# A diagonal product for the residual, split integers, and a last sample in two halves

## What was changed

- fc1 multiplies by the integers themselves (w1f becomes fc1_q - 128 in F32R); hT is split into a high part x1h and a remainder x1l, both F32R, and each product is two matmuls that add up in PSUM. The column scales move into Silu's activation. The load and multiplication by s1 go.
- add_z goes. A diagonal of the ratio per token (ident times rs_1) is built by POOL (samples 0, 3, 5, 7) or ACT (1, 2, 4, 6), and turn_z adds diagonal times normalised input in PSUM. Statistics and addition read PSUM instead of the SBUF tile.
- The last sample of the last stage is handled as parts 7 and 8 of two token groups each, from peak_h to the store.
- The bank tables and the four lists of calls, from about the eighteenth of the 32 block steps on, are in a new order, with some calls on another engine (all copy_q on ACT, rescale_h(0) on DVE, and others).

```diff
+        def part(n):
+            return (n, 0, C) if n < NB - 1 else (NB - 1, (n - NB + 1) * 2, (n - NB + 1) * 2 + 2)
...
-            sp.dma_start(s1_sb[:], s1.partition_broadcast(P)).then_inc(s["ffn_in"], 16)
...
                     ins = pool.tensor_scalar(w1f[:], q1_sb[:], -128.0, None, ALU.add)
-                    ins = pool.tensor_tensor(w1f[:], w1f[:], s1_sb[:], ALU.mult)
...
+            def split_h(n):
...
+                pool.tensor_copy(x1h[n % 2][:], hT[n % 2][:]).then_inc(s["hh_ready"], 1)
+            def rest_h(n, **by):          # on POOL (3, 5, 6, 7) or DVE (0, 1, 2, 4)
...
+                pool.tensor_tensor(x1l[n % 2][:], hT[n % 2][:], x1h[n % 2][:].bitcast(F32), ALU.subtract)\
+                    .then_inc(s["hl_ready"], 1)
+            def diagonal(n, **by):        # POOL
...
+                pool.tensor_tensor(tok(rr[n % 2]), ident[:].unsqueeze(1).broadcast_to([P, C, P]), over(rs_1[:, n, :]),
+                                   ALU.mult).then_inc(s["dg_done"], 1)
+            def diagonal(n, **by):        # ACT
...
+                for c in range(C):
+                    last = act.activation(rr[n % 2][:, c * P:(c + 1) * P], ident[:], ACT.Identity, scale=rs_1[:, n, c:c + 1])
...
-                act.activation(y[n % 2][:, k, :], bank[B_F[n][k]][:], ACT.Silu, bias=vec_sb[:, 2 + k:3 + k])\
+                act.activation(y[n % 2][:, k, :], bank[B_F[n][k]][:], ACT.Silu, bias=vec_sb[:, 2 + k:3 + k],
+                               scale=vec_sb[:, 8 + k:9 + k])\
...
             def fc1(n, k, **by):
-                    pe.wait_ge(s["hT_ready"], n + 1)
+                    pe.wait_ge(s["hl_ready"], n + 1)
...
-                pe.matmul(bank[B_F[n][k]][:], w1f[:, k * P:(k + 1) * P], hT[n % 2][:], start=True, stop=True)\
-                  .then_inc(s["h1_done"], 1)
+                w = w1f[:, k * P:(k + 1) * P]
+                pe.matmul(bank[B_F[n][k]][:], w, x1h[n % 2][:], start=True, stop=False)
+                pe.matmul(bank[B_F[n][k]][:], w, x1l[n % 2][:], start=False, stop=True).then_inc(s["h1_done"], 1)
...
             def turn_z(n, **by):
+                pe.wait_ge(s["dg_done"], n + 1)
-                turn_centered(bank[B_Y[n]], zT[n % 2], s["z_turned"])
+                for c in range(C):
+                    o = slice(c * P, (c + 1) * P)
+                    pe.matmul(bank[B_Y[n]][:, o], zT[n % 2][:, o], cmat[:], start=True, stop=False)
+                    last = pe.matmul(bank[B_Y[n]][:, o], rr[n % 2][:, o], row(xT, n)[:, o], start=False, stop=True)
...
             def down_o(n, **by):
-                for c in range(C):
+                m, a, b = part(n)
+                for c in range(a, b):
...
-            def add_z(n):
-                scaled_sum(n, rr[n % 2], row(xT, n), rs_1, bank[B_Y[n]], "rr_done")
...
-                stats(n, rr[n % 2], std, mvd, "std_ready")
+                stats(n, bank[B_Y[n]], std, mvd, "std_ready")
...
-                scaled_sum(n, row(res, n), rr[n % 2], rsd, row(res, n), "d_added")
+                scaled_sum(n, row(res, n), bank[B_Y[n]], rsd, row(res, n), "d_added")
...
             def peak_h(n):
-                dve.wait_ge(s["hb_done"], n * C + C)
+                m, a, b = part(n)
+                dve.wait_ge(s["hb_done"], m * C + b)
...
-            (vector) gated(7, 3); peak_h(7); scales_h(7); invert_h(7); divide_h(7); magic_h(7); round_h(7); lift_h(7)
-            rescale_h(7, hq_done=7); add_o(2, res_whole=3); ...
+            (vector) gated(7, 0); lift_h(6); gated(7, 1); add_o(3, res_whole=3); gated(7, 2); peak_h(7); gated(7, 3)
+            scales_h(7); invert_h(7); divide_h(7); peak_h(8); magic_h(7); scales_h(8); invert_h(8); round_h(7)
+            divide_h(8); lift_h(7); magic_h(8); rescale_h(7, hq_done=7); round_h(8); lift_h(8); rescale_h(8)
...
-            (tensor) turn_hq(7, 2, t_ready=22); down_o(7, t_ready=24)
+            (tensor) turn_hq(7, 0, t_ready=20); turn_hq(7, 1, o_added=4); turn_hq(7, 2, t_ready=22); turn_hq(8, 0, t_ready=23)
+            turn_hq(8, 1, t_ready=24); turn_hq(8, 2, t_ready=25); down_o(7, o_added=5); down_o(8, o_added=7)
```

More of the change, by code:

```diff
@@ L39, with sandwich @@
 LAST = STEPS - NB
[L40 to L58, removed]
+B_A = (4, 6, 4, 7, 7, 6, 1, 2)
+B_H = (6, 6, 0, 2, 0, 2, 3, 6)
+B_F = ((5, 6, 5, 6), (1, 7, 5, 7), (0, 7, 0, 1), (2, 6, 4, 1), (3, 6, 6, 0), (5, 5, 0, 4), (6, 4, 5, 3), (5, 4, 2, 0))
+B_Z = (1, 2, 7, 0, 0, 1, 2, 0)
+B_Y = (1, 2, 2, 0, 1, 1, 3, 6)
+B_E = (0, 1, 1, 6, 2, 7, 0, 3)
+B_R = (0, 5, 1, 6, 5, 7, 7, 3)
+B_I = (6, 1, 6, 0, 3, 4, 0, 2)
+B_S = (3, 6, 7, 0, 1, 4, 1, 7)
+B_Q = (2, 5, 5, 3, 6, 1, 0, 6)
+B_G = ((2, 1, 5, 1), (4, 1, 2, 7), (2, 6, 1, 0), (3, 5, 1, 5), (4, 5, 6, 3), (1, 5, 2, 4), (0, 2, 7, 2), (6, 6, 1, 6))
+B_U = ((3, 4, 2, 3), (6, 7, 0, 1), (5, 7, 3, 5), (5, 3, 2, 6), (5, 7, 1, 5), (0, 6, 5, 2), (5, 3, 4, 1), (4, 2, 3, 4))
+B_T = ((6, 3, 4), (6, 7, 0), (3, 2, 0), (5, 7, 1), (1, 1, 0), (1, 6, 7), (3, 4, 3), (4, 5, 4), (5, 4, 5))
+B_O = (4, 4, 3, 5, 0, 1, 3, 0, 3)
+B_W = (4, 5, 6)
+B_V = 5
+def sandwich(nc, x, wa, wo, w1, w2, vb, wri, vecs, q1, q2, s2, wgu, wd, out):
     with ExitStack() as ctx:
@@ L212, in spread, with hidden, per_block @@
             return t[:, 0:blocks].unsqueeze(2).broadcast_to([P, blocks, QB])
+        def part(n):
+            return (n, 0, C) if n < NB - 1 else (NB - 1, (n - NB + 1) * 2, (n - NB + 1) * 2 + 2)
+        def hidden(t, n):
+            _, a, b = part(n)
+            return t[:, a * INNER:b * INNER]
+        def per_block(t, n):
+            _, a, b = part(n)
+            return t[:, a * HB:b * HB]
         def vec(n, col):
@@ L260, in _ @@
                 sp.dma_start(wos, wo[i]).then_inc(s["wo_in"], 16)
[L262 to L265, removed]
+            for n in range(NB + 1):
+                m, a, b = part(n)
+                sp.wait_ge(s["o_added"], n + 1)
+                sp.dma_start(out[m, a * P:b * P].rearrange("(c p) d -> p c d", p=P),
+                             tok(row(res, m))[:, a:b, :]).then_inc(s["out_sent"], 16)
+            sp.wait_ge(s["out_sent"], 16 * (NB + 1))
         @block.gpsimd
@@ L433, in inv_o @@
                 pool.wait_ge(s["sqo_done"], n + 1)
-                rsqrt(veo[:, n, :], rso[:, n, :], *mean_sq(n, acco, mvo, summed), EPS).then_inc(s["rso_ready"], 1)
+                m, a, b = part(n)
+                src, scale = mean_sq(m, acco, mvo, summed)
+                step(pool.tensor_scalar(veo[:, m, a:b], src[:, a:b], scale, EPS, ALU.mult, ALU.add))
+                pool.tensor_tensor(rso[:, m, a:b], veo[:, m, a:b], nhalf[:, 0:b - a], ALU.pow).then_inc(s["rso_ready"], 1)
+            def split_h(n):
+                pool.wait_ge(s["hT_ready"], n + 1)
+                if n < 2:
+                    pool.wait_ge(s["h_done"], (STEPS - 1 + n) * K)
+                else:
+                    pool.wait_ge(s["h1_done"], (n - 1) * K)
+                pool.tensor_copy(x1h[n % 2][:], hT[n % 2][:]).then_inc(s["hh_ready"], 1)
+            def rest_h(n, **by):
+                pool.wait_ge(s["hh_ready"], n + 1)
+                after(pool, by)
+                pool.tensor_tensor(x1l[n % 2][:], hT[n % 2][:], x1h[n % 2][:].bitcast(F32), ALU.subtract)\
+                    .then_inc(s["hl_ready"], 1)
+            def diagonal(n, **by):
+                pool.wait_ge(s["ratio_done"], n + 1)
+                need(pool, "z_turned", n - 1)
+                after(pool, by)
+                pool.tensor_tensor(tok(rr[n % 2]), ident[:].unsqueeze(1).broadcast_to([P, C, P]), over(rs_1[:, n, :]),
+                                   ALU.mult).then_inc(s["dg_done"], 1)
             def over(ap):
@@ L486, in rescale_h @@
             def rescale_h(n, **by):
-                p = n % 2
+                m, a, b = part(n)
+                p, blocks = m % 2, (b - a) * HB
                 pool.wait_ge(s["hs_done"], n + 1)
                 after(pool, by)
-                pool.tensor_tensor(blocked(hb[p], C * HB), blocked(qx[p], C * HB), spread(scl[p], C * HB), ALU.mult)\
+                pool.tensor_tensor(blocked(hidden(hb[p], n), blocks), blocked(hidden(qx[p], n), blocks),
+                                   spread(per_block(scl[p], n), blocks), ALU.mult)\
@@ L499, in _ @@
[L499 to L503, removed]
@@ new lines, in _ @@
+            inv1(29); sum2(26); round1(28); inv2(26); round1(29); inv_a(0, VAR); sum2(27); sum1(30); inv_a(1, VAR)
+            inv2(27); inv1(30); sum1(31); gain_h(0, SUM); sum2(28); round1(30); inv1(31); inv_a(2, SUM); inv2(28)
+            ratio_h(0, SUM); split_h(0); round1(31); sum2(29); inv_a(3, VAR); gain_h(1, VAR); ratio_h(1, VAR)
+            gain_h(2, SUM); center_h(2, hp_done=2); inv2(29); split_h(1); inv_a(4, SUM); split_h(2); sum2(30)
+            gain_h(3, SUM); diagonal(0); gain_h(4, VAR); inv2(30); ratio_h(2, SUM); sum2(31); inv_a(5, VAR)
@@ new lines, in _ @@
+            split_h(3); inv_d(0, VAR); rest_h(3, hl_ready=3); ratio_h(3, SUM); inv_2(0, VAR); gain_h(5, SUM)
```

(132 more changed lines are left out.)

364 lines of the change are left out of this document (162 added, 202 removed).

## The computation

```python
def _L0_ffn_ref(x, ...):          # integer weights, F = 512
    residual = x
    h = (x - mu) * rsqrt(var + EPS) * ln_gamma + ln_beta
    y = silu(h @ ((fc1_q - 128.0) * fc1_scales) + fc1_bias)
    z = y @ ((fc2_q - 128.0) * fc2_scales) + fc2_bias
    return residual + 0.5 * z

def _L1_ffn_ref(x, w_gate, w_up, w_down):   # I = 352
    h = silu(fp4_linear(x, w_gate)) * fp4_linear(x, w_up)
    return fp4_linear(h, w_down)   # fp4_linear quantises its input in blocks of 16
...
x = x + _layernorm(_L0_ffn_ref(_layernorm(x), ...))
x = x + _layernorm(_L1_attn_ref(_layernorm(x), ...))
x = x + _layernorm(_L1_ffn_ref(_layernorm(x), ...))
```

## The kernel as it stood

| what | value |
| --- | --- |
| median of 3 runs | 631.24 us (630.68 to 632.88) |
| the profiled execution: its own time, its span | 632.63 us, 630.8 us |
| PE busy | 573.4 us (91%) |
| DVE busy | 526.5 us (83%) |
| ACT busy | 519.0 us (82%) |
| POOL busy | 384.5 us (61%) |
| mean granted TensorE clock | 0.968 |

### Profiler output for the unedited kernel

One profiled execution on the slowest core, in us unless ns is written; L12 is line 12 of the kernel. 1 busy time (PEld: TensorE's weight loads), 2 busy tenths in 40 slices (PEclk: granted clock), 3 DMA queues, 4 the chain that ended last, 5 costly groups with the idle time before them and its releaser, 6 DMA issues.

```text
span 630.8 us, 8557 instructions
## 1 busy us (share of the span) xinstructions
PE 573.4 (91%) x2315; PEld 349.4 (55%) x2315; DVE 526.5 (83%) x1657; ACT 519.0 (82%) x1046; POOL 384.5 (61%) x461
## 2 busy tenths in 40 slices
PE   4689999999999999999999999999999977667984
PEld 2246656655655655556655566656555545345674
DVE  7886878778678678889889777769999999999994
ACT  3879899899899899998899996679999999942342
POOL 6434654743753753988735758777786947542466
PEclk9889999999999999999999999999999997798996
DMA  9200000010000010000000000000000000000003
GB/s 266 74 1 2 1 20 1 1 30 1 0 22 0 2 30 1 0 6 1 2 0 1 1 2 1 1 0 2 2 0 2 1 2 0 17 2 17 1 1 100
DMA packets 13103, 9.63 MB, mean 15 GB/s; under 512 B 960, under 2 KB 11648, under 8 KB 13056
## 3 DMA queue, kind: packets, MB, share of 16 engines
q1 hardware_dynamic: 13056, 9.09, 5.0%
HBM read 6.99 MB, written 2.10 MB: 14 GB/s over the span
## 4 chain that ended last, share of the span: by engine, by line
PE 59%; DVE 23%; ACT 7%; POOL 6%; issue 4%; DMA 1%; POOLq 0%; SPq 0%; DVEq 0%; ACTq 0%
PE bank L966 14%; PE bank L903 8%; PE bank L921 4%; PE bank L955 4%; PE bank L957 4%; PE bank L956 4%; PE bank L938 4%; PE bank L1062 3%; PE bank L931 3%; PE bank L926 3%; PE bank L1071 3%; PE bank L1041 2%; DVE res L1246 2%; DVE qx L1563 2%; DVE rT L1630 1%
## 5 line engine op out<-in xcount | busy, mean ns | idle before, releaser
L955 PE MATMUL bank<-x1h,w1h 128*128 128x512 f32 x128 | 85.0, 664 | 2.5 <-DVE x1l L1395 1.6
L333 POOL TENSOR_SCALAR ve<-mv 128x4 f32<-128x4 f32 x32 | 18.1, 564 | 100.7 <-DVE mv L1382 100.4
L966 PE MATMUL bank<-rT,iT 128*128 128x512 f32 x128 | 65.4, 593 | 0.0
L966 PE MATMUL bank<-hS,iT 128*128 128x512 f32 x128 | 65.4, 593 | 0.0
L1125 PE MATMUL bank<-wguT,xT 128*128 128x352 f32 x128 | 50.0, 528 | 11.4 <-ACT xT L811 7.3
L1362 DVE BATCH_NORM_STATS2 st<-bank 128x6 f32<-128x128 f32 x128 | 28.4, 284 | 31.6 <-PE bank L903 31.6
L574 ACT ACTIVATE hS<-bank,vb_sb 128x512 f32<-128x512 f32 x64 | 43.8, 687 | 13.0 <-PE bank L957 12.7
L957 PE MATMUL bank<-x1h,w1l 128*128 128x512 f32 x128 | 50.6, 396 | 0.0
L956 PE MATMUL bank<-x1l,w1h 128*128 128x512 f32 x128 | 50.3, 393 | 0.0
L574 ACT ACTIVATE rT<-bank,vb_sb 128x512 f32<-128x512 f32 x64 | 44.0, 688 | 4.9 <-PE bank L957 4.8
L1125 PEld LDWEIGHTS bank<-wguT,xT 128*128 128x128 f32 x128 | 26.0, 219 | 27.4 <-ACT xT L811 8.8
(11 more groups left out here) (256 smaller groups left out, 1808.4 us busy)
## 6 DMA issues: line engine op xcount, KB each, us to landing
res<-in_x SPq DMA_DIRECT2D x8, 256.0 KB, 4.7
iT<-in_w SPq DMA_DIRECT2D x8, 256.0 KB, 2.8
out_x<-res SPq DMA_DIRECT2D x8, 256.0 KB, 2.3
iT<-in_wa SPq DMA_DIRECT2D x4, 193.5 KB, 3.1
q_sb<-in_q SPq DMA_DIRECT2D x2, 256.0 KB, 5.1
s_sb<-in_s SPq DMA_DIRECT2D x2, 256.0 KB, 5.6
iT<-in_wo SPq DMA_DIRECT2D x4, 64.0 KB, 1.9
wgu_sb<-in_wgu SPq DMA_DIRECT2D x2, 128.0 KB, 5.2
```

Of the source, the lines that this page charges most:

```text
L955: pe.matmul(bank[c % 2][:], hi, x1h[n % 2][:], start=True, stop=False)
L966: mm = pe.matmul(bank[2][:], w2s[n // NB % 2][:, c * P:(c + 1) * P], hq4[c][:], start=(c == 0), stop=(c == K - 1))
```

## A guess before measuring

The prediction took PE as full up to 490 us, DVE and ACT at 95 to 98% from 460 to 550 us, then a mostly DVE chain with a serial end; 631.2 - 4 (middle) - 4 (tail) = 623 us, range 614 to 632.

## Measured

The kernel needs nearly the same time, 0.42% more.

The changed kernel takes 634.63 us (median of 9 runs, 631.88 to 636.49) against 630.68 us for the kernel before beside it; the ratio is 1.0042, with a 95% interval of 1.0026 to 1.0057. The forecast was 623 us, range 614 to 632. The profiled execution took 634.63 us, its span is 632.8 us.

The account below looks back on a forecast made before the run.

Parts of the forecast that it names:

- 4 us for the middle: Integer FFN pass, eight samples: of PE's 6.7 us gain only 4 us counted for the end, all three engines being nearly full.
- PE gains 6.7 us, of which 4 us reach the end.: Integer FFN pass: 32 split products give back 13.8 us, 32 diagonal products take 7.1 us; 4 us counted for the end.
- POOL has a quarter of its time free and takes 15 us.: Integer FFN pass: POOL gains eight copies, four subtractions, four diagonals, some 15 us, with about a quarter of its time free.
- the rival: POOL becomes the wait ahead of first products and turns, about 1 us per sample, ending at 634 us; slower had chance 0.15.
- DVE loses 10.9 us and takes 2.5.: Integer FFN pass: DVE loses 32 additions of 0.342 us, 10.9 us, and takes half the subtractions, about 2.5 us.
- the sentence that other work changes engines: Elementwise work: the orders hand other work between engines, which eats part of DVE's gain; no size given.
- The tail gives 4 us.: After the last quantisation: half a sample shrinks the steps by about 1.0, 2.7, 0.5, 0.5 us; DVE adds 0.7; 4 us less.
- The 2.7 us from 24 matmuls becoming 12: Tail: with half a sample at the end, the 24 matmuls (5.34 us) shrink by about 2.7 us.
- not 0.7: Tail: DVE's six steps grow by some 0.7 us in fixed cost when the last sample is halved.
- ACT takes 4.5 us more.: Elementwise work: ACT gains 16 diagonals of about 0.28 us, 4.5 us.

## Looking back

### Why the prediction was wrong

The forecast was 8 us faster, and the kernel came out 0.42% slower. The main cause: DVE sets the end, and its list got longer, not shorter. From 490 to 615 us DVE is 98% busy in both kernels, and at 490 us the changed kernel has 134.5 us of DVE work left where the kernel before had 129.7. Over the whole span DVE is busy 531.9 us where it was 526.5. In the six traced kernels with the new orders DVE idles 8.3 to 9.2 us after 490 us, and the span follows the rest: 627.0 us with 128.2 us of DVE work left, 641.6 us with 143.1.

As far as the runs separate it, what lengthened the list is the new orders with their moved calls, more than the split. By the ratios of the runs, the halves alone took 1.1 us off the kernel before; the new orders, the moved calls and the scales in Silu, with the additions still on DVE, then cost 12.6 us and made DVE 8.0 us busier; the diagonal in place of the additions gave back 11.9 us; the split on top cost 3.0 us. In sum that is the 0.42%, 2.6 us, that the change lost. The forecast's failed step is the balance behind its 4 us for the middle: DVE was to lose 10.9 us and take 2.5, and the moved calls stood in it without a number. Measured, DVE's busy time rose by 5.4 us.

- *PE gains 6.7 us, of which 4 us reach the end.* The price was nearly right, 0.40 us back for each first product and 0.88 us a sample for the diagonals, 5.8 us net. The step from it to the end failed: the 4 us assumed that DVE, ACT and POOL would let that relief through. With PE lighter the chain between 424 and 462 us moved to POOL. The split as a whole, on the kernel with the diagonal, is a loss: taking it out made the kernel 3.0 us faster (631.49 us), although the first products cost PE 12.8 us more. Without the diagonal it made no difference (643.62 and 643.71 us).
- *POOL has a quarter of its time free and takes 15 us.* This failed too, and the rival was named: POOL, in order, as the wait ahead of each product. Leaving out its copies and subtractions, 10.5 us, and the products' wait for them made the changed kernel 6.4 us faster (628.66 us). That the rival's 634 us was nearly what was measured is in part luck: it let POOL eat both gains, and the larger loss, the moved calls, was not in it. A free share over 30 us did not help a list in which roots of 1.0 us each stand between a sample's copies and its products.
- *DVE loses 10.9 us and takes 2.5.* The 10.9 was count times mean duration; four additions in a row overlap and take 1.1 us, so 8.9 us of busy time. Then the sentence that other work changes engines, which eats part of the gain, was not worked out from the lists. DVE took 20 more statistics (6.2 us with their joins), three evictions (2.4 us), eight scalings (1.7 us), the 2.9 us of subtractions and 3.3 us more of time lost to POOL. It gave away 12 other statistics (3.7 us with their joins) and two evictions (1.5 us). With the 8.9 us of additions gone that is 2.4 us more; the rest of the 5.4 us, the last sample's steps in halves among it, was not followed call by call. Leaving out the subtractions alone made the changed kernel 4.2 us faster (630.37 us).
- *The tail gives 4 us.* With the halves alone the kernel before gained 1.1 us (1.7 us between the two traces). The transposes and copies gave 1.6 us and the steps behind the matmuls 1.8, both more than forecast. The 2.7 us from 24 matmuls becoming 12 was a misreading of the new order, which puts both halves of the last product behind the last transposes: 24 matmuls still take 4.85 us, 0.5 us less. And DVE's last steps end 2.2 us later, not 0.7: two were stretched while POOL ran, by 1.6 us together, a scale to 1.01 us (0.18 us undisturbed) and the last rescaling to 1.61 us (0.88 us for the first half's).
- *ACT takes 4.5 us more.* The diagonals took 5.1 us, and Silu 2.7 us more, since the scales are now an operand per partition (782 instead of 689 ns each); that was left out.

The worth of a part depends on what stands beside it: the diagonal gave 11.9 us without the split and 8.6 us with it, and the split cost 3.0 us with the diagonal and nothing without it. Open is which of the moved calls costs most, since no run moved one back, and how much of the 12.6 us comes from additions standing in orders that were laid out without them, since no run put the diagonals into the old orders. Open is also how much PE's relief would be worth if the split's copies cost nothing: leaving out POOL's part of the split (6.4 us) helped more than taking all of it out (3.0 us), and for DVE's part (4.2 us) the runs scatter too much to say.

### What to carry to other kernels

Where several engines are over 90% busy, price a change by the lists of all of them, moved calls included, and ask which one becomes the wait; a gain on one that is full today is worth only the distance to the next. Before halving a tail, follow the order of calls to its end: two halves that queue behind one step are still one piece. Work for POOL can cost DVE too, when long instructions of both run on SBUF operands at the same moment, so the price of an instruction there depends on what it meets.

### What the runs showed of the hardware

A DVE multiplication of two SBUF operands that started while POOL ran a multiplication of 128x1408 waited for its end: 2.89 us instead of 0.69, ending 0.55 us after POOL's. When DVE started first, it kept its 0.69 us and POOL's took 2.85 instead of 2.59 us. The Trainium skill, page "SBUF — State Buffer", section "SBUF: two separate sides", describes the port pair of the two as "an exclusive lock, not a bandwidth split"; both traces agree. Not every meeting costs: a DVE reduction of one operand kept its 1.62 us beside the same POOL instruction, and DVE's 128x512 instructions of two operands took 0.66 to 0.69 us beside POOL's roots of 128x4 (1.01 us undisturbed), as they do alone. Such meetings shift with everything ahead of them, and the total lost in one execution was 1.3 to 8.9 us in the changed kernel and its variants with the diagonal, 8.2 and 13.1 us in the two without it. That may be why the runs of one kernel scatter by up to 7.8 us here; it was not tested.

A Silu of 128x512 with its scale as an operand per partition takes 782 ns, with the scale as a constant 689 ns. The Trainium skill, page "ScalarE: Activation LUTs", section "What ACT_TABLE_LOAD costs", puts each such operand at about 93 ns; the trace agrees.
